# The order of scores and transposes within a step of an attention loop

## The edit

In each step of the loop both scores matmuls are issued first. The eight transposes follow them, four and four, where scores and transposes alternated in pieces. In an octet's first step the batch of `pv` stays between the two halves of the transposes; in the other steps that have one it stays at the head of the step.

```diff
                 if batch_due and not octet_begins:
                     multiply(u)
+                if scores_due:
+                    for j in range(2):
+                        score(u, j)
                 if turns:
                     turn(t, 0)
-                if scores_due:
-                    score(u, 0)
                 if octet_begins:
-                    if scores_due:
-                        score(u, 1)
                     multiply(u)
                 if turns:
                     turn(t, 1)
-                if scores_due and not octet_begins:
-                    score(u, 1)
```

## The program it belongs to

```python
def _L0_gnn_ref(h, adj, Wq, bq, Wk, bk, Wv, bv, Wo, bo):      # 8 heads of 32
    q, k, v = (split_heads(h @ W.T + b) for W, b in ((Wq, bq), (Wk, bk), (Wv, bv)))
    scores = jnp.einsum('bhqd,bhkd->bhqk', q, k) / np.sqrt(32)
    scores = jnp.where((adj == 0)[None, None], -jnp.inf, scores)
    attn = jax.nn.softmax(scores, axis=-1)
    out = jnp.einsum('bhqk,bhkd->bhqd', attn, v)
    return merge_heads(out) @ Wo.T + bo

def _L1_gnn_ref(x, adj, W, b):
    mi, mj = x @ W[:, :256].T, x @ W[:, 256:].T
    a = adj.astype(x.dtype)
    deg = a.sum(axis=1)
    return deg[None, :, None] * (mi + b) + jnp.einsum('ij,bjo->bio', a, mj)

x = _layernorm(x + _L0_gnn_ref(x, adj, ...))      # x: 8 x 1024 x 256
x = _layernorm(x + _L1_gnn_ref(x, adj, ...))
```

## Where the time went without the edit

| | |
|---|---|
| time, median of 3 runs | 228.16 us (227.78 to 229.71) |
| the profiled execution: its time | 228.79 us |
| its span on the slowest core | 226.8 us |
| spans of the 8 cores | 219.9 to 226.8 us |
| TensorE busy | 203.6 us, 90% |
| VectorE busy | 143.0 us, 63% |
| ScalarE busy | 143.4 us, 63% |
| GpSimd busy | 50.8 us, 22% |

### Its profile

How to read it: one execution, slowest core, us unless ns; L and a number is a source line. 1 busy time by engine, 2 the same in 40 slices (tenths; PEclk the granted TensorE clock), 3 DMA queues, 4 the chain that set the end, 5 groups by cost and what they waited for, 6 DMA issues and landing times.

```text
span 226.8 us, 4122 instructions; the slowest of 8 cores (219.9 to 226.8 us)
## 1 busy us (share of the span) xinstructions
PE 203.6 (90%) x1504; PEld 141.0 (62%) x1504; DVE 143.0 (63%) x287; ACT 143.4 (63%) x262; POOL 50.8 (22%) x93
## 2 busy tenths in 40 slices
PE   6769965599899999999999999999999998999990
PEld 6134454489657667667756566776755676568890
DVE  0013572347879988887988577888657885052573
ACT  2014651456889979978998677998867697111132
POOL 0020954000001008104103000410380043502043
PEclk9999986969999999999999999999999999999997
DMA  6557799889799780000000000000059900000014
GB/s 113 156 156 211 147 251 245 198 203 207 150 335 245 79 253 12 0 0 3 1 3 3 0 3 0 0 0 3 1 137 273 333 3 1 3 0 0 3 46 139
DMA packets 10595, 22.22 MB, mean 98 GB/s; under 512 B 1872, under 2 KB 5712, under 8 KB 10576
## 3 DMA queue, kind: packets, MB, share of 16 engines
q1 hardware_dynamic: 7408, 13.37, 23.7%
q0 software_dynamic: 2592, 8.39, 13.8%
q10 hardware_dynamic: 576, 0.20, 0.5%
HBM read 12.52 MB, written 1.05 MB: 60 GB/s over the span
## 4 chain that ended last, share of the span: by engine, by line
PE 77%; issue 6%; ACT 5%; DMA 5%; DVE 4%; POOL 1%; SPq 1%; POOLq 0%; DVEq 0%; ACTq 0%
PE turned L690 25%; PE pv L678 14%; PE scores L703 12%; PE scores L712 5%; DMA xT_sb<-xT_dram 5%; PE misc L638 3%; ACT ring L405 3%; PE misc L618 3%; PE turned L638 3%; PE pv L594 3%; PE turned L594 2%; PE pv L608 2%; DVE probsT L524 2%; PE scores L594 2%; ACT probsT L391 1%
## 5 line engine op out<-in xcount | busy, mean ns | idle before, releaser
L504 DVE CUSTOM_DVE_ANT_0 ring<-scores,mask 128x1024 f32<-128x1024 f32 x64 | 77.7, 1214 | 17.0 <-PE scores L703 16.8
L690 PE MATMUL turned<-ident,ring 128*128 128x128 f32 x512 | 80.4, 283 | 3.3 <-ACT probsT L391 2.2
L405 ACT ACTIVATE ring<-ring,low 128x1024 f32<-128x1024 f32 x64 | 73.6, 1150 | 8.5 <-DVE low L504 8.4
L690 PEld LDWEIGHTS turned<-ident,ring 128*128 128x128 f32 x512 | 58.9, 143 | 27.9 <-issue 19.1
L703 PE MATMUL scores<-k_stack,q_stack 128*128 128x512 f32 x128 | 60.8, 490 | 8.2 <-issue 8.0
L391 ACT ACTIVATE probsT<-turned 128x512 f32<-128x512 f32 x64 | 38.1, 596 | 22.1 <-PE turned L690 18.0
L524 DVE COPY probsT<-turned 128x512 f32<-128x512 f32 x47 | 32.4, 690 | 22.6 <-PE turned L690 22.2
L678 PE MATMUL pv<-probsT,v_rows 128*32 128x256 f32 x512 | 34.1, 385 | 0.1
L703 PEld LDWEIGHTS scores<-k_stack,q_stack 128*128 128x128 f32 x128 | 24.6, 198 | 9.7 <-issue 9.0
L678 PEld LDWEIGHTS pv<-probsT,v_rows 128*32 128x32 f32 x512 | 13.6, 109 | 14.9 <-issue 9.2
L277 POOL TENSOR_TENSOR guard<-sums,recip 128x8 f32<-128x8 f32 x8 | 1.7, 207 | 85.6 <-DVE recip L533 85.6
(11 more groups left out here) (95 smaller groups left out, 212.6 us busy)
## 6 DMA issues: line engine op xcount, KB each, us to landing
xT_sb<-adj_dram SPq DMA_DIRECT2D x4, 512.0 KB, 11.0
q_stack<-adjT_dram POOLq DMA_DIRECT2D x4, 512.0 KB, 7.6
k_stack<-adjT_dram POOLq DMA_DIRECT2D x4, 512.0 KB, 11.7
k_stack<-parts SPq DMA_DIRECT2D x12, 128.0 KB, 4.4
k_stack<-k_parts SPq DMA_DIRECT2D x12, 128.0 KB, 2.4
rows<-adj_dram POOLq DMA_DIRECT2D x2, 512.0 KB, 5.7
q_stack<-parts SPq DMA_DIRECT2D x8, 128.0 KB, 5.2
q_stack<-parts POOLq DMA_DIRECT2D x8, 128.0 KB, 5.8
```

The costliest lines, as they stand in the source:

```text
L405: act.activation(ring[:, e % RING, :], ring[:, e % RING, :], ACT.Exp, bias=low[:, e:e + 1], scale=-1.0, accum_out=sums[:, e // OCT % 2, e ...
L504: nc.vector.tensor_tensor_reduce(ring[:, e % RING, :], scores[:, e % 2, :], mask[:, query_tile(e), :], -SCALE, 3e38, ALU.add, ALU.min, low ...
L690: mm = nc.tensor.transpose(turned[j][:, c * P:(c + 1) * P], ring[:, t % RING, k * P:(k + 1) * P], ident[:, :])
```

## Expected

TensorE, busy 126.7 of the 130 us between 60 and 190 us, was taken to set the pace. With the step's sum unchanged, the terms came to about 1 us less: 227.2 us, range 223.8 to 230.4.

## Timing with the edit

The edit cost 1.9% of the run time.

The changed kernel takes 232.26 us (median of 4 runs, 230.70 to 233.26) against 228.44 us for the kernel before (median of 4, 227.78 to 229.71): a ratio of 1.0189, with a 95% interval of 1.0140 to 1.0238. It is slower, as the whole interval lies above 1. Ratios here compare only the executions in the faster of two states of the chip, so they are not the quotients of the medians. The profiled execution took 232.34 us, and its slowest core, core 6, spans 230.2 us.

A forecast was written before the change was run, and what follows sets the result against it.

The forecast's parts named there:

- the step's sum: TensorE's chain in one loop step: scores and transposes alternating or in runs take the same 1.35 us in either order.
- scores behind pv pay about as much as transposes did: In 24 steps scores now follow pv; expected to pay about the 0.15 us surcharge that transposes paid there.
- scores reach VectorE earlier: Scores reach VectorE up to 0.9 us earlier, and a waiting transpose no longer holds up a score; credited with about 1 us.
- how soon a `turned` bank: On TensorE, the time from one use of a turned bank to the next was said to stay about 0.9 us.
- The slower side: Eight octet starts each wait about 0.4 us for ScalarE's two copies, giving about 231 us; slower by over 1%: chance 0.19.
- a score which waits for a stack: In TensorE's order, a score waiting for a stack now holds up both halves of the turn; no size given.

## Looking back

### Why the prediction was wrong

The main cause of the measured loss is that the second half of the eight transposes ends later in the 24 steps that begin with a batch of pv, the multiplication by the values. Behind pv that half was done after 0.59 + 0.23 + 0.44 = 1.26 us; with both scores in front it is done after 0.66 + 0.89 = 1.55 us, and the first half after 1.11 instead of 0.59 us. ScalarE and VectorE take their work in program order. The copy of a late half holds up the exponential or the scores that are queued behind it, and that delay comes back to TensorE as a wait.

The runs that show it, by the stretch from the first pv to the last matmul (158.6 us before, 161.3 changed, means of the cores): with the scores first only in the other 40 steps it took 157.9 us. With the changed order everywhere, but the eight transposes between the two scores in those 24 steps, it took 158.6 us; the second half then ends 0.44 + 0.45 + 0.44 = 1.33 us behind pv (an estimate from the chains' rows for one score and for four transposes). With the first half of the transposes early and the second as late as 0.59 + 0.47 + 0.44 = 1.50 us it took 161.0 us. So an early first half gave back 0.3 us, and the late second half alone brought nearly the whole loss. VectorE's waits for the second half, between 60 and 200 us on one core, go with it: 18.7 us before, 27.0 changed, 19.7, 20.8 and 25.6 us in these three kernels. The times agree: ratios to the kernel before of 1.0028, 1.0050 and 1.0127, against 1.0189 for the change. Every order with a late second half also has both scores ahead of it, and no run parts the two. That the late transposes count, and not the early scores, is read from the order of VectorE's queue below: a late copy holds up scores that are ready, and scores that are ready early hold up no copy.

How the delay comes back can be read on VectorE. Its timeline on core 1 of the changed kernel, ahead of an octet's start (an octet is eight units of the loop):

```profile
87.66 0.69 DVE L524 COPY probsT<-turned 128x512 f32<-128x512 f32 x1 [0.70 <-PE turned L690]
88.27 1.21 DVE L504 CUSTOM_DVE_ANT_0 ring<-scores,mask 128x1024 f32<-128x1024 f32 x1
89.41 0.08 DVE L504 DVE_READ_ACCUMULATOR2_ANT low<- 128x1 f32 x1
```

The chain of TensorE around it:

```profile
85.09 1.00 PE pv L678 x16
...
89.55 0.73 PE scores L703 x2
```

The same place of the kernel before, on core 1, VectorE first:

```profile
87.30 0.69 DVE L524 COPY probsT<-turned 128x512 f32<-128x512 f32 x1 [0.67 <-PE turned L690]
...
89.05 0.08 DVE L504 DVE_READ_ACCUMULATOR2_ANT low<- 128x1 f32 x1
```

```profile
85.01 1.00 PE pv L678 x16
...
89.73 0.47 PE scores L703 x2
```

VectorE stands idle for 0.70 us, until the transposes that it must copy first are done. Its next scores had been made before that, in front of these very transposes. Only after the copy does it read them and free their bank, at 89.49 us; TensorE's next score, which had waited 0.48 us for it, starts at 89.55. The list of waits puts this down to VectorE, but VectorE itself was waiting for TensorE. The kernel before has an idle time of 0.67 us at this place too; what changed is when it ends. The copy starts 2.57 us behind the start of pv where it was 2.29, and the bank is free 4.40 us behind it where it was 4.12. TensorE asks for that bank earlier now, as the scores stand ahead of the transposes in the octet's first step; before, they started 4.72 us behind pv, when the bank had long been free. The opening table of the Trainium skill's page "TensorE: Matmul & The Clock Gate" calls the queues of ScalarE and VectorE strictly first in, first out. This trace agrees: the copy with its 0.70 us of waiting keeps its place ahead of scores that are ready.

Point by point:

- That the step's sum is the same in either order was right. Two scores take 0.47 us in the chain and eight transposes 0.88 at best; a clean pair of steps, from pv to pv, went from 3.93 to 3.98 us.
- That scores behind pv pay about as much as transposes did was near. Two scores behind pv take 0.66 us where 0.47 is usual, a surcharge of 0.19 for 0.15. The kernel with one score behind each of those pv has a stretch 0.7 us longer than the one with none (158.6 against 157.9 us), and this 0.7 us holds a small delay of the transposes too, so the hand-over is not the main cause.
- That scores reach VectorE earlier, and that this is worth about 1 us, was near as far as it went: the first halves of the octets gained 1.30 us, and with the scores first only in the other 40 steps the stretch was 0.7 us shorter than before, though the time was not (ratio 1.0028, 1.0000 to 1.0057). The step that failed stands right beside it. The prediction asked only how soon a `turned` bank, the PSUM bank of four transposes, is used again, found about 0.9 us as before, and took the transposes as unmoved. But what comes earlier in a fixed sum puts something else later. When the transposes end, and what queues behind their copies, had to be counted as well. The second halves of the octets lost 4.20 us; with the scores first only in the other 40 steps they still lost 1.73, but the first halves gained 2.16. The new order in the 24 steps with pv at their head makes the difference, about 3.3 us from the first pv to the last matmul on the median core (157.8 against 161.2 us).
- The slower side was put at about 231 us, by octet starts that each wait 0.4 us for ScalarE's two copies. The size was right for four of the seven octet starts inside the loop, as these intervals without second-layer work grew by 0.35 to 0.43 us (5.23 to 5.62 us twice), but that was luck: the wait was for VectorE's release of the scores. When four of VectorE's copies were moved to ScalarE, the wait moved there too, 0.55 us, and nothing came back (ratio 1.0182). The prediction missed the second part of the loss: each of the four intervals with second-layer matmuls grew by 0.27 to 0.33 us, from the late start of ScalarE's chain.
- That a score which waits for a stack (the keys or queries of a head, brought by a transfer) now holds up both halves of the transposes was counted without a size. The first pv started at 58.8 us on the mean of the cores before and at 59.0 us after, but cores lie between 55.3 and 63.3 us there, with the transfers, so a part of this size stays open. On the slowest core of the profiled executions the span grew by 3.4 us (226.8 to 230.2 us), of which the stretch explains 2.9 and the later first pv 0.5. The rest of the 3.8 us by which the medians differ is not explained by any run here.

A lower clock can be left out. The windows of core 6 of the changed kernel (us, busy time and counts of the five engines' rows, granted clock, share and rate of the DMA engines):

```profile
60.00:100.00 40.00, 38.44 (x339) 27.03 (x340) 34.87 (x63) 36.30 (x66) 6.63 (x7) 1.00 0.42 134
100.00:140.00 40.00, 38.12 (x310) 25.44 (x308) 30.29 (x62) 31.97 (x60) 5.93 (x10) 1.00 0.01 2
140.00:190.00 50.00, 48.31 (x390) 32.55 (x390) 38.21 (x78) 39.28 (x75) 12.97 (x22) 1.00 0.26 85
```

The granted clock is 1.00, the upper of its two levels (2.4 GHz), in all three, as before, though the transposes stand in runs of eight. TensorE's busy time in these 130 us is 124.9 us, against 126.7 before: waiting, not slower work. The Trainium skill's page "TensorE: Matmul & The Clock Gate", section "Part 4: PE-mode transpose", says that the full clock doesn't engage for transposes. Mixed with other matmuls as here, the trace does not agree: the granted clock stays at 1.00, and the measurement decides.

### What to carry to other kernels

Where one engine feeds two kinds of work to engines that take them in order, its order within a step is a schedule for the others. When a piece is brought forward, write down for each product when it ends, before and after, and what queues behind its consumer. A wait in the list names the last link only: when a cure makes the same wait appear under another name, look one link further back, to the product that came late.

### What the runs showed of the hardware

- The first work behind a batch of pv (matmuls on 32 columns of the array each) took longer in the chain, whichever it was: 0.59 us for four transposes where 0.44 is usual, 0.66 us for two scores where 0.47 is usual. A single score behind pv took 0.44 us in the chain, where 0.23 is usual.
- A wait costs TensorE more than its length. The scores that had waited 0.48 us for VectorE at an octet's start took 0.73 us in the chain for two, 0.26 us more than the usual 0.47.
